# Turning the normalised input by DMA from its fp16 parts

**Profiler page.** One profiled execution on the slowest core, in us unless ns is written; L12 is line 12 of the kernel. 1 busy time (PEld: TensorE's weight loads), 2 busy tenths in 40 slices (PEclk: granted clock), 3 DMA queues, 4 the chain that ended last, 5 costly groups with the idle time before them and its releaser, 6 DMA issues.

```text
span 706.0 us, 22215 instructions
## 1 busy us (share of the span) xinstructions
PE 620.6 (88%) x8677; PEld 452.8 (64%) x8677; DVE 569.7 (81%) x1531; ACT 477.5 (68%) x740; POOL 499.3 (71%) x297
## 2 busy tenths in 40 slices
PE   2775999998999989898999999898999899998731
PEld 1742667776777767676777767576677677776531
DVE  1556797799989998799989998799889998899343
ACT  2044778886878777687788777587788787886420
POOL 2033568787788778687888878687788778877352
PEclk9777999999999999999999999999999999999785
DMA  5000000000001100100001100100001000000010
GB/s 157 1 0 16 3 17 3 17 17 17 3 3 32 33 3 2 35 18 17 2 3 32 32 3 3 35 17 17 2 4 46 17 2 3 17 18 2 1 32 15
DMA packets 14214, 12.30 MB, mean 17 GB/s; under 512 B 2223, under 2 KB 11668, under 8 KB 14100
## 3 DMA queue, kind: packets, MB, share of 16 engines
q1 hardware_dynamic: 13632, 10.62, 5.1%
q10 hardware_dynamic: 468, 0.15, 0.1%
HBM read 6.44 MB, written 2.10 MB: 12 GB/s over the span
## 4 chain that ended last, share of the span: by engine, by line
PE 58%; DVE 22%; issue 8%; ACT 8%; DMA 2%; POOL 2%; ACTq 0%; DVEq 0%; POOLq 0%
PE work L529 13%; PE score L460 8%; PE work L504 8%; PE score L467 6%; PE work L520 4%; DVE blk_max L807 4%; DVE turned L802 4%; PE work L454 4%; PE score L477 4%; PE work L455 3%; PE work L456 3%; ACT p_hi L704 2%; DVE quad_max L815 2%; DVE att L794 2%; PE work L578 2%
## 5 line engine op out<-in xcount | busy, mean ns | idle before, releaser
L403 POOL TENSOR_TENSOR p_lo<-p,p_hi 128x1536 f16<-128x1536 f32 x64 | 198.8, 3106 | 0.9 <-ACT p_hi L704 0.9
L396 POOL TENSOR_TENSOR y_lo<-y_sb,y_hi 128x1024 f16<-128x1024 f32 x64 | 136.7, 2135 | 67.8 <-ACT y_hi L699 67.7
L695 ACT ACTIVATE y_sb<-work 128x512 f32<-128x512 f32 x128 | 76.4, 597 | 96.8 <-PE work L456 95.3
L802 DVE STREAM_TRANSPOSE turned<-score 128x1536 f32<-128x1536 f32 x64 | 113.3, 1771 | 33.9 <-PE score L467 33.8
L529 PE MATMUL work<-vo,z_sb 128*128 128x128 f32 x1024 | 131.3, 281 | 3.6 <-ACT z_sb L710 3.5
L529 PEld LDWEIGHTS work<-vo,z_sb 128*128 128x128 f32 x1024 | 119.1, 191 | 10.8 <-ACT z_sb L710 6.2
L807 DVE TENSOR_REDUCE blk_max<-turned 128x48 f32<-128x1536 f32 x64 | 112.2, 1753 | 2.5
L409 POOL TENSOR_TENSOR att_odd<-att_odd,u_sb 128x512 f32<-128x512 f32 x56 | 77.6, 1386 | 35.8 <-ACT u_sb L725 35.4
L725 ACT ACTIVATE u_sb<-work,rden 128x128 f32<-128x128 f32 x224 | 63.8, 368 | 54.0 <-DVE rden L790 54.0
L715 ACT ACTIVATE p<-score,g_max 128x1536 f32<-128x1536 f32 x64 | 98.6, 1541 | 2.3 <-PE score L467 2.3
L704 ACT ACTIVATE p_hi<-p 128x1536 f16<-128x1536 f32 x64 | 94.0, 1468 | 0.0
(11 more groups left out here) (138 smaller groups left out, 1112.9 us busy)
## 6 DMA issues: line engine op xcount, KB each, us to landing
x_in<-_attn_hidden_states_dram SPq DMA_DIRECT2D x8, 256.0 KB, 3.0
xn<-xn SPq DMA_DIRECT2D x32, 64.0 KB, 2.5
x_res<-_attn_hidden_states_dram SPq DMA_DIRECT2D x8, 256.0 KB, 2.8
out_dram<-x_out SPq DMA_DIRECT2D x8, 256.0 KB, 2.1
y_lo<-shift SPq DMA_DIRECT2D x64, 2.0 KB
wq_sb<-in_L_attn_w_q_dram SPq DMA_DIRECT2D x1, 512.0 KB, 4.6
wk_sb<-in_L_attn_w_k_dram SPq DMA_DIRECT2D x1, 512.0 KB, 6.1
wv_sb<-in_L_attn_w_v_dram SPq DMA_DIRECT2D x1, 512.0 KB, 7.4
```

Of the source, the lines that this page charges most:

```text
L396: pool.tensor_tensor(y_lo[p.s % 4][:].rearrange("d h p r x -> d (h p r x)"), y_sb[p.s % 2][:].rearrange("d h n -> d (h n)"), y_hi[p.s % 4] ...
L403: pool.tensor_tensor(p_lo[p.s % 4][:], p32[p.s % 2][:], p_hi[p.s % 4][:], ALU.subtract).then_inc(p_ready, 1)
L695: act.activation(y_sb[py.s % 2][:, h, :], work[h][:], ACT.Copy).then_inc(y_copied, 1)
L802: dve.transpose(turned[:], score[p.s % 2][:]).then_inc(turned_ready, 1)
```

**Starting point.**

| what | value |
|---|---|
| median of 3 runs | 708.58 us |
| profiled execution | 707.74 us, span 706.0 us |
| TensorE (PE) matmul busy | 620.6 us, 88% |
| PE weight loads (PEld) busy | 452.8 us, 64% |
| VectorE (DVE) busy | 569.7 us, 81% |
| ScalarE (ACT) busy | 477.5 us, 68% |
| GpSimd (POOL) busy | 499.3 us, 71% |
| chain that ended last | PE 58%, DVE 22%, issue 8%, ACT 8%, DMA 2%, POOL 2% |
| DMA packets | 14214, 12.30 MB |

**Reference program.**

```python
def block(x):
    h = layernorm(x)
    q, k, v = h @ w_q, h @ w_k, h @ w_v               # 16 heads of 64
    # a query sees its own segment of 64 rows, and every 4th row up to 256 away
    mask = where(same_segment | (diff > 0 & diff % 4 == 0 & diff <= 256), 0, -inf)
    a = softmax(q @ k.T * 64**-0.5 + mask) @ v @ w_o
    x = x + layernorm(a)
    h = layernorm(x)
    w_eff = up_aux @ (lora_up @ (lora_down @ down_aux))
    return x + layernorm(h @ W.T + b + h @ w_eff.T)
```

**Modification.** The four fp32 transposes on TensorE and the two ScalarE copies and two VectorE subtractions that took them out of PSUM are gone. SyncE (SP) issues 16 DMA transposes for each batch instead, each of a 128x128 fp16 tile, from `xv_hi` and `xv_lo` to the same four turned tiles: eight for `xC` three steps into the batch, eight for `xT` one step later. For that, normalisation, class copy and value forms are made earlier (steps 1, 2, 2 in place of 2, 3, 5). TensorE waits for `xC` before a batch's first projection and for `xT` before its first use in the scores; the step that turned tiles has the order of an ordinary step now.

```diff
@@ -46,7 +46,7 @@
 LAG_TAIL = 10
 LAST_LAG = LAG_TAIL + 6
 
-G_LOAD, G_STATS, G_NORM, G_CLASS, G_XT, G_XV = 0, 0, 2, 3, 4, 5
+G_LOAD, G_STATS, G_NORM, G_CLASS, G_XV, G_XC, G_XT = 0, 0, 1, 2, 2, 3, 4
 
 
 class Pos:
@@ -224,10 +224,8 @@
         xn_class_ready = sem("xn_class_ready")
         xv_hi_ready = sem("xv_hi_ready")
         xv_ready = sem("xv_ready")
-        xT_done = sem("xT_done")
-        xC_hi_ready = sem("xC_hi_ready")
-        xT_hi_ready = sem("xT_hi_ready")
-        xT_ready = sem("xT_ready")
+        xC_turned = [sem(f"xC_turned{i}") for i in range(2)]
+        xT_turned = [sem(f"xT_turned{i}") for i in range(2)]
         y_done = sem("y_done")
         y_copied = sem("y_copied")
         y_hi_ready = sem("y_hi_ready")
@@ -322,6 +320,18 @@
                     wait_step(sp, shift_ready, p, 1, 1)
                     row = y_lo[p.s % 4][0:1, :, :, :, :].rearrange("o h p r x -> o (h p) (r x)")
                     sp.dma_start(row, shift[p.s % 2][:]).then_inc(shift_placed[p.s % 2], 16)
+                p = Pos(i, s, 0)
+                if p.g == G_XC and p.valid(TOTAL):
+
+                    wait_batch(sp, xv_ready, p, 1, 1)
+                    sp.sem_inc(sp_passed, 1)
+                    for xv, xC in ((xv_hi, xC_hi), (xv_lo, xC_lo)):
+                        for r in range(DIL):
+                            sp.dma_start_transpose(xC[p.par][:, r, :], xv[p.par][:, r, :]).then_inc(xC_turned[p.par], 16)
+                if p.g == G_XT and p.valid(TOTAL):
+                    for xv, xT in ((xv_hi, xT_hi), (xv_lo, xT_lo)):
+                        for c in range(NP):
+                            sp.dma_start_transpose(xT[p.par][:, c * P:c * P + P], xv[p.par][:, DIL + c, :]).then_inc(xT_turned[p.par], 16)
                 p = Pos(i, s, LAG_TAIL)
                 if p.g == GROUPS - 1 and p.valid(TOTAL):
 
@@ -540,26 +550,20 @@
             def step(i, s):
                 py, ps, pm, pv = (Pos(i, s, lag) for lag in (LAG_Y, LAG_S, LAG_SHIFT, LAG_PV))
                 prev = Pos(i, s, LAG_PV + 1)
-                p, pf = Pos(i, s, 0), Pos(i, s, LAG_TAIL + 5)
-                new = p.g == G_XT and p.valid(TOTAL)
+                pf = Pos(i, s, LAG_TAIL + 5)
                 tail = pf.g == GROUPS - 1 and pf.valid(TOTAL)
                 if ps.valid(TOTAL):
                     if isinstance(i, int) and PAIR * i + s == LAG_S:
 
                         pe.wait_ge(dve_setup, 7)
                     scores_begin(ps)
-                if new or tail:
-
-                    if new or prev.valid(TOTAL):
+                if py.valid(TOTAL) and py.g == 0:
+
+                    wait(pe, xC_turned[py.par], py, 16 * 2 * DIL, 16 * 2 * DIL)
+                if tail:
+
+                    if prev.valid(TOTAL):
                         bank_free(py, prev, 0)
-                if new:
-
-                    wait_batch(pe, xn_ready, p, 1, 1)
-                    for r in range(DIL):
-                        last = pe.transpose(work[0][:, r * P:(r + 1) * P], xn[:, DIL + r, :], ident[:])
-                    last.then_inc(xT_done, 1)
-                elif tail:
-
                     wait_batch(pe, hid_ready, pf, 1, 1)
                     for r in range(DIL):
                         last = pe.transpose(work[0][:, r * P:(r + 1) * P], hid[:, r, :], ident[:])
@@ -568,8 +572,11 @@
                     bank_free(py, prev, 0)
                     project(py, 0)
                 if ps.valid(TOTAL):
+                    if ps.g == 0:
+
+                        wait(pe, xT_turned[ps.par], ps, 16 * 2 * NP, 16 * 2 * NP)
                     scores_middle(ps)
-                    if new or tail:
+                    if tail:
                         scores_end(ps)
                 if tail:
 
@@ -580,21 +587,18 @@
                 if py.valid(TOTAL):
                     bank_free(py, prev, 1)
                     project(py, 1)
-                if ps.valid(TOTAL) and not (new or tail):
+                if ps.valid(TOTAL) and not tail:
                     scores_end(ps)
-                if new:
-
-                    wait_batch(pe, xT_ready, p, 1, 1)
                 if tail:
 
                     wait_batch(pe, ffn_ready, pf, 1, 1)
-                if py.valid(TOTAL) and (new or tail):
+                if py.valid(TOTAL) and tail:
                     project(py, 0)
                 if pv.valid(TOTAL):
 
                     wait_step(pe, p_ready, pv, 1, 1)
                     wait_batch(pe, xv_ready, pv, 1, 1)
-                    first = 1 if new or tail else 0
+                    first = 1 if tail else 0
                     for n, h in enumerate((first, 1 - first)):
 
                         if py.valid(TOTAL):
@@ -604,13 +608,13 @@
                         if n == 0:
                             attend_class(pv, h, first)
                     attend_local(pv, 0, first)
-                if pm.valid(TOTAL) and not (new or tail):
+                if pm.valid(TOTAL) and not tail:
                     shift_class(pm)
                 if pv.valid(TOTAL):
                     attend_local(pv, 1, first)
                     attend_class(pv, 1 - first, first)
                 if pm.valid(TOTAL):
-                    if new or tail:
+                    if tail:
                         shift_class(pm)
                     shift_local(pm)
                 if pv.valid(TOTAL):
@@ -638,7 +642,6 @@
 
 
             pe.wait_ge(w_loaded, 64)
-            pe.wait_ge(xT_ready, 1)
             for c in range(PAIRS_W):
                 pe.transpose(score[0][:, c * P:c * P + P], wq_sb[:, c * P:c * P + P], ident[:])
                 pe.transpose(score[1][:, c * P:c * P + P], wk_sb[:, c * P:c * P + P], ident[:])
@@ -672,15 +675,8 @@
         def _(act):
             def step(i, s):
                 py, pm, ph, pv = (Pos(i, s, lag) for lag in (LAG_Y, LAG_SHIFT, LAG_SHIFT + 1, LAG_PV))
-                p = Pos(i, s, 0)
-                if p.g == G_XT and p.valid(TOTAL):
-
-                    wait_batch(act, xT_done, p, 1, 1)
-                    wait_batch(act, shifted, p, GROUPS, -GROUPS)
-                    act.activation(xC_hi[p.par][:], work[0][:].rearrange("d (j r) -> d r j", r=DIL), ACT.Copy).then_inc(xC_hi_ready, 1)
-                    act.activation(xT_hi[p.par][:], work[0][:], ACT.Copy).then_inc(xT_hi_ready, 1)
                 pf = Pos(i, s, LAG_TAIL + 5)
-                turned_first = p.g == G_XT and p.valid(TOTAL) or pf.g == GROUPS - 1 and pf.valid(TOTAL)
+                turned_first = pf.g == GROUPS - 1 and pf.valid(TOTAL)
                 if pf.g == GROUPS - 1 and pf.valid(TOTAL):
 
                     wait_batch(act, hidT_done, pf, 1, 1)
@@ -841,12 +837,6 @@
             def step(i, s):
                 ps, pv = Pos(i, s, LAG_S), Pos(i, s, LAG_PV)
                 p = Pos(i, s, 0)
-                if p.g == G_XT and p.valid(TOTAL):
-                    wait_batch(dve, xT_hi_ready, p, 1, 1)
-                    dve.tensor_tensor(xT_lo[p.par][:], work[0][:], xT_hi[p.par][:], ALU.subtract)
-                    wait_batch(dve, xC_hi_ready, p, 1, 1)
-                    dve.tensor_tensor(xC_lo[p.par][:], work[0][:].rearrange("d (j r) -> d r j", r=DIL), xC_hi[p.par][:],
-                                      ALU.subtract).then_inc(xT_ready, 1)
                 pt = [Pos(i, s, LAG_TAIL + n) for n in range(7)]
                 tail = [q.g == GROUPS - 1 and q.valid(TOTAL) for q in pt]
                 pm = Pos(i, s, LAG_TAIL + 3)
@@ -875,7 +865,6 @@
 
                     wait_batch(dve, x_rstd_ready, p, 1, 1)
                     wait_batch(dve, xv_ready, p, 1, 0)
-                    wait_batch(dve, xT_done, p, 1, 0)
                     for t in range(NP):
                         last = dve.tensor_scalar(xn[:, DIL + t, 1:D], x_in[p.par][:, t, 1:D], x_mv[:, t, 0:1], x_rstd[:, t:t + 1],
                                                  ALU.subtract, ALU.mult)
```

**Forecast.** The prediction took TensorE to set the pace in the steady part, at 8.80 us a plain step. From 708.6 us it took 17 for seven turning steps and 2 for the first batch: about 690, stated as 691 us, range 682 to 714.

**Effect.** Change in run time: +6.9%.

The changed kernel takes 756.75 us (median of 6 runs, 753.48 to 762.1) against 708.37 us beside it: a ratio of 1.0693, 95% interval 1.0651 to 1.0735. The profiled execution has a span of 753.9 us, 47.9 us more than before, though TensorE, ScalarE and VectorE lost the work of turning. TensorE's matmul busy time rose by 11.8 us (620.6 to 632.4), and the time in which it runs no matmul by 36.1 us. A run more than 1.5% above the fastest of its kernel counts as slow and is left out of comparisons, which concerns two runs of the last experiment alone (758.74 and 759.3 us).

A forecast was written before the change was run, and what follows sets the result against it.

The forecast's parts named there:

- What the DMA adds is off the path if it is quick: Transposes on SyncE's queue: first eight released about 9 us into a step, needed 10 us later; second eight have some 11.
- the main case: Whole kernel: DMA transposes stay off the path and the time falls to 691 us; chance of faster by over 0.2% 0.74.
- The way to the other side: Transposes run serially at about 2.4 us each, stalling TensorE some 9 us in seven batches: about 755 us; chance slower 0.23.
- The small shift row has a couple of us to spare: SyncE's queue: the shift row, 1.77 us in the chain, shares it with the transposes with a couple of us spare.
- The step falls from 11.8 to about 9.3 us, 17 us in all: The turning step, one in eight, shortens without TensorE's turning and its copies; 7 x 2.4 = 17 us over seven batches.
- Some of the wait on the attention sum stays: VectorE work crowds into three neighbouring steps with about 1.5 us free each, so not the full 3.0 us returns.
- The first batch: Turning and its copies stand in the chain from 15.66 to 19.29 us; perhaps 2 us come back unless weights are late.

The follow-up runs named there:

- the last experiment: The changed kernel with the tail's normalisation (a_ln) moved ahead of the fp16 copy xv_hi in VectorE's program; 746.7 and 756.61 us.

**Why the prediction was wrong.**

The cause of the measured outcome is that SyncE issues the DMA transposes one after another, at best 1.27 us apart, so that the eight tiles of xC take 11.8 us from the first issue to TensorE's use of them (11.8 to 12.4 in the seven batches), where the schedule leaves 6.7 to 8.6 us. TensorE waits 31.5 us for them in seven batches, and the seven steps of first projection grow from 62.4 to 107.8 us; these 45.3 us are by far the largest of the changes that make up the 47.9 us by which the span grew. With only four transposes in a burst from the third batch on, read and waited for as before, the kernel took 719.7 us in place of 756.75, the same as with the later transposes left out (720.69). The burst also starts late: its source was complete 8.4 us before the first issue, but SyncE's program has the transposes behind a shift row that waits for VectorE. Whether they would hide if they stood ahead of that row was not tried.

- **"What the DMA adds is off the path if it is quick": the step that failed.** The prediction gave the main case no duration for a transpose, and a time of 10 us from release to need, where 6.7 to 8.6 us were measured. Eight issues take 10.6 to 11.3 us by themselves, and the last tile lands 2.3 us after its issue begins. Even 10 us would not have held them. The Trainium skill, "VectorE: DVE Perf Modes", section "The three transpose paths", gives 1309 ns for a DMA transpose of 128x128 in bf16. Eight in a row are by that, as an estimate, 10.5 us. The trace, with fp16 tiles, agrees with 1.27 us from issue to issue.
- **The way to the other side** was named as transposes that run one after another, with 755 us. The mechanism is the right one, but its terms were not: it took 2.4 us apiece and a stall of 9 us a batch. Measured are 1.27 us apiece and a stall of 4.5 us on average. The rest came mainly from a low granted clock behind the stall (0.79 in the four steps of first projection that took over 16 us) and from VectorE, for whose attention sum TensorE waits 20.7 us against 7.1 before. That the total agrees is luck.
- **"The small shift row has a couple of us to spare": wrong.** It leaves SyncE in program order, behind eight transposes. With the transposes of six batches written to tiles that nobody reads the kernel took 734.88 us, without them 720.69; TensorE's wait for the row was 14.8 against 3.9 us. So in those kernels some 14 us are lost without anyone waiting for a turned tile. In the full change this wait is 5.5 us, as TensorE, held up by the tiles, comes to the row later.
- **"The step falls from 11.8 to about 9.3 us, 17 us in all": too much.** With the turning left out of six batches and the old schedule kept, the step fell by 1.7 us to 9.95 and the kernel to 696.81 us from 706.1. The 1 us wait for VectorE's attention sum stayed in it.
- **"Some of the wait on the attention sum stays": right in kind, far too small.** The crowded steps are a cost of their own. With only the constants of the schedule changed, and tiles turned on TensorE as before, the kernel took 724.04 us against 706.1, and the wait for the attention sum grew from 7.1 to 21.8 us. The fp16 copy and the tail's normalisation now fall into one step, and where one stands beside a GpSimd instruction it is done only once that has ended: 1.76 us in three of eight copies, which otherwise take 0.67, and 2.96 us in six groups of four normalisations, which make 1.3 us at 0.33 each.
- **The first batch** gave back 3.6 us where 2 were expected.

The parts don't simply add up. With the tail's normalisation put ahead of the fp16 copy TensorE's wait for VectorE fell from 20.7 to 9.3 us, and the kernel still took 756.61 us in the run that was traced (746.7 in the other), as the waits on DMAs grew by 11.7 us. The burst began no earlier: VectorE's 8x128 `shift`, on which it hangs, now fell beside a GpSimd instruction and took 2.15 in place of 0.28 us. By the medians, as a ladder: removal alone 706 to 697, the earlier schedule to 721, issuing the transposes to 735, and waiting for them to about 755 (1.0693 x 706). In another order the rungs would differ. The second rung is too high for the schedule alone, as the second batch still turned its tiles by DMA there, and its step of first projection took 16.60 us against 8.78; 18 to 20 us, from the kernel with only the schedule changed, is the better figure.

**What to carry to other kernels.**

Price a DMA by what its queue's engine spends on each issue, times the number of issues, and hold that against the time from release to first use. Look for the release in the queue's program and not in the data: what stands ahead of the issues there, and what it waits for. Add everything small that leaves from the same queue behind them. Work taken off an engine is worth only what the path through it shortens, and the schedule that feeds the new path has to be priced as a change of its own: here it cost 18 to 20 us where the removal gave 8 to 9, before a single transpose was issued.

**What was not expected of the hardware.**

A stall costs more than its length. After the 3.36 us wait that ends at 189.54 us the first matmuls keep their 0.39 us, and then, in the timeline of TensorE of the changed kernel, the same instruction is slow; the earlier pair, behind the 2.57 us wait, shows it too:

```profile
175.77 0.39 PE L464 MATMUL work<-xC_hi,g_hi 128*128 128x512 f16 x1 [2.57 <-DVE att L790]
...
177.48 0.61 PE L464 MATMUL work<-xC_hi,g_hi 128*128 128x512 f16 x1
...
191.30 0.61 PE L464 MATMUL work<-xC_hi,g_hi 128*128 128x512 f16 x1
```

The granted clock of these two steps is 0.87 and 0.88, and of the four steps of first projection that took over 16 us it is 0.79; that is the lower of two levels (1.2 in place of 2.4 GHz) for a part of the step. In the six other batches (waits of 3.60 to 5.47 us) the first matmul behind the wait takes 0.61 us already. Here 13.77 - 8.80 - 3.36 = 1.6 us came on top of the wait. It isn't the wait alone that decides. With the later transposes left out, VectorE made TensorE wait 2.56 us in such a step, and it kept 1.00 (windows view):

```profile
332.37:343.88 11.51, 8.95 (x134) 6.40 (x133) 10.69 (x33) 7.17 (x11) 10.70 (x7) 1.00 0.01 2
```

In the same run four of six such steps were granted 0.87 and took 12.8 to 13.1 us. Their waits were 2.35 to 2.55 us, no longer than that one. What tells them apart was not found.

A second thing is how VectorE's instructions stretch beside GpSimd's. In the kernel with the normalisation put first, the 8x128 `shift`, 0.28 us by itself, took 2.14 to 2.16 us in six steps, each time until some 0.14 us after GpSimd's `p_lo` ended. What it lost was set by how long that instruction still ran, and not by its own size.
